# A key maximum over the partitions: by a spread matmul and a VectorE pass, in place of GpSimd's partition operation

### Which function is being tuned?

```python
def _gat(inp, adj_mask, W, a):
    h = inp @ W
    f1 = h @ a[:F_, 0]
    f2 = h @ a[F_:, 0]
    e = leaky_relu(f1[:, :, None] + f2[:, None, :], 0.2)
    if adj_mask is not None:
        e = where(adj_mask[None] > 0, e, NEG_INF)
    return elu(softmax(e, axis=2) @ h)

out = relu(x @ mlp1_w + mlp1_b)                  # x: 16 x 1024 x 256
residual = out
out = elu(_gat(relu(out), None, W_fc, a_fc)) + residual
out = relu(out @ mlp2_w + mlp2_b)
residual = out
out = elu(_gat(relu(out), adj, W_hand, a_hand)) + residual
x = layernorm(x + relu(out))
```

### What does the change do?

GpSimd's `low2` step goes out. A new TensorE step `lspr`, straight ahead of `srow`, multiplies the 128 partition results, spread as weights, with the identity, so that every partition of PSUM bank 2 holds all 128. VectorE's `k2b` now waits for that matmul and reduces the row of 128 itself, with one wait of its own (`link`) between the reduction and the two operations that were there. Nothing else moves in the lists.

```diff
-        gath:5:1 gath:6:1 gath:7:1 rstd:1:2 low2:0:1 scat:0:0 ...
+        gath:5:1 gath:6:1 gath:7:1 rstd:1:2  scat:0:0 ...
-        mlp1:6:0 mlp1:7:0 krow:0:0 h:0:0 srow:0:1 krow:1:0 h:1:0 ...
+        mlp1:6:0 mlp1:7:0 krow:0:0 h:0:0 lspr:0:1 srow:0:1 krow:1:0 h:1:0 ...
-LINKS = {"gap": 2, "dsum": 3, "k2a": 3, "rows2": 5, "add": 5}
+LINKS = {"gap": 2, "dsum": 3, "k2a": 3, "k2b": 1, "rows2": 5, "add": 5}
-                    elif kind == "low2":
-                        wait(pool, low2_ready, T(1, 1, ahead))
-                        pool.sem_inc(waited_pool)
-                        pool.partition_all_reduce(low2_all[:], low2[:], P, ALL_MAX).then_inc(low2_shared, 1)
+                    elif kind == "lspr":
+                        wait(pe, low2_ready, T(1, 1, ahead))
+                        pe.matmul(ps[:, 2, 0:P], low2[:].to_broadcast([P, P]), ident[:], start=True, stop=True)\
+                          .then_inc(low2_spread, 1)
                     elif kind == "k2b":
-                        wait(dve, low2_shared, T(1, 1, ahead))
+                        wait(dve, low2_spread, T(1, 1, ahead))
+                        link(dve.tensor_reduce(low2_all[:], ps[:, 2, 0:P], AX.X, ALU.max))
                         dve.tensor_scalar(lift[:], low2_all[:], 1.0, None, ALU.add)
                         dve.tensor_scalar(key_pos[:], key2(1), low2_all[:], 1.0, ALU.add, ALU.add)\
                            .then_inc(pos_ready, 1)
```

More of the change, by code:

```diff
@@ L13 @@
 AX = mybir.AxisListType
-ALL_MAX = bass.bass_isa.ReduceOp.max
 P = 128
@@ L33 @@
         gden:2:1 gden:3:1 gden:4:1 gden:5:1 gden:6:1 gden:7:1 gath:0:1 gath:1:1 gath:2:1 rstd:0:2 gath:3:1 gath:4:1
-        gath:5:1 gath:6:1 gath:7:1 rstd:1:2 low2:0:1 scat:0:0 scat:1:0 scat:2:0 scat:3:0 scat:4:0 scat:5:0 scat:6:0
+        gath:5:1 gath:6:1 gath:7:1 rstd:1:2  scat:0:0 scat:1:0 scat:2:0 scat:3:0 scat:4:0 scat:5:0 scat:6:0
         scat:7:0 T:0:0 T:1:0 T:2:0 T:3:0 T:4:0 T:5:0 T:6:0 T:7:0 T:8:0 T:9:0 cum:0:0 T:10:0 T:11:0 T:12:0 T:13:0
@@ L43 @@
         mlp2:4:1 tr:6:1 mlp2:5:1 tr:7:1 xt:1:0 h2:4:1 h2:5:1 mlp2:6:1 mlp2:7:1 mlp1:4:0 h2:6:1 h2:7:1 mlp1:5:0
-        mlp1:6:0 mlp1:7:0 krow:0:0 h:0:0 srow:0:1 krow:1:0 h:1:0 frow:0:0 res:1:1 h:2:0 res:2:1 h:3:0 h:4:0 res:3:1
+        mlp1:6:0 mlp1:7:0 krow:0:0 h:0:0 lspr:0:1 srow:0:1 krow:1:0 h:1:0 frow:0:0 res:1:1 h:2:0 res:2:1 h:3:0 h:4:0 res:3:1
         h:5:0 aspr:0:1 bspr:0:1 h:6:0 h:7:0 turn:0:0 att2:0:1 att2:1:1 att2:2:1 att2:3:1 att2:4:1 att2:5:1 att2:6:1
@@ L305, in build @@
             sem("rsum2_ready"), sem("added"), sem("moments_ready"), sem("var_ready"), sem("shift_ready"))
-        sums_ready, step_ready, low2_shared, rstd_ready = (
-            sem("sums_ready"), sem("step_ready"), sem("low2_shared"), sem("rstd_ready"))
+        sums_ready, step_ready, low2_spread, rstd_ready = (
+            sem("sums_ready"), sem("step_ready"), sem("low2_spread"), sem("rstd_ready"))
         class Turn:
```

### Where does the old version spend its time?

The page is one execution under the profiler, slowest core; times in us unless marked ns, Lnnn a source line. Parts: engine busy times, 40 slices in busy tenths (PEclk is TensorE's granted clock), DMA queues, the critical chain, the costliest instruction groups (busy, mean ns, idle before and its releaser), DMA issues.

```text
span 2679.5 us, 32150 instructions
## 1 busy us (share of the span) xinstructions
PE 2230.0 (83%) x9424; PEld 1630.7 (61%) x9424; DVE 1383.4 (52%) x2783; ACT 1346.9 (50%) x2172; POOL 606.8 (23%) x815
## 2 busy tenths in 40 slices
PE   4778898887979989797997879799788987979664
PEld 3456575665747566574756657476574756658353
DVE  5236473554626356563635647265563635656345
ACT  2343654645455464645546364465545546464533
POOL 1221312122131312313132231302213121231300
PEclk6889999998989989898998989899898998999877
DMA  4252614326251442625245261432625144262410
GB/s 145 102 165 79 201 49 156 110 99 193 75 169 71 139 151 94 192 79 160 76 127 168 86 196 64 150 101 98 192 75 182 64 136 149 94 193 79 146 62 24
DMA packets 210683, 327.61 MB, mean 122 GB/s; under 512 B 35602, under 2 KB 118290, under 8 KB 210580
## 3 DMA queue, kind: packets, MB, share of 16 engines
q1 hardware_dynamic: 177812, 225.69, 26.1%
q0 software_dynamic: 32768, 100.88, 11.2%
HBM read 175.31 MB, written 151.20 MB: 122 GB/s over the span
## 4 chain that ended last, share of the span: by engine, by line
PE 54%; DMA 24%; issue 10%; DVE 6%; SPq 2%; POOL 2%; ACT 2%; POOLq 0%; DVEq 0%; ACTq 0%
DMA got<-sums,split_i 13%; PE ps L646 8%; PE ps L651 5%; PE ps L715 5%; PE ps L668 4%; PE ps L627 4%; PE ps L625 4%; PE ps L626 4%; DMA h_sorted<-sorted_rows 4%; PE ps L679 3%; DMA sums<-s_out 3%; PE ps L705 2%; DMA sorted_rows<-hrow,rank_i 2%; DMA out_dram<-y 2%; PE ps L588 2%
## 5 line engine op out<-in xcount | busy, mean ns | idle before, releaser
L715 PE MATMUL ps<-h,p 128*128 128x259 f32 x2048 | 467.0, 386 | 8.0 <-ACT p L844 5.0
L715 PEld LDWEIGHTS ps<-h,p 128*128 128x128 f32 x2048 | 391.5, 192 | 92.9 <-issue 28.8
L646 PE MATMUL ps<-h_sorted,steps 128*128 128x512 f32 x512 | 290.3, 677 | 111.6 <-POOL steps L510 109.5
L1058 DVE SCALAR_TENSOR_TENSOR p<-alpha,key_rest,beta 128x512 f32<-128x512 f32 x256 | 186.8, 746 | 315.3 <-PE ps L715 303.3
L798 ACT ACTIVATE s_out<-ps 128x512 f32<-128x512 f32 x256 | 152.0, 594 | 314.3 <-PE ps L651 171.2
L668 PE MATMUL ps<-post,w_sb 128*128 128x256 f32 x1024 | 242.1, 385 | 22.2 <-DVE post L1019 22.2
L492 POOL DMA_INDIRECT sorted_rows<-hrow,rank_i x128 | 154.0, 1203 | 458.0 <-DVE rank_i L989 346.5
L646 PEld LDWEIGHTS ps<-h_sorted,steps 128*128 128x128 f32 x512 | 103.5, 216 | 245.6 <-POOL steps L510 136.3
L510 POOL TENSOR_SCALAR steps<-tri,e_key 128x128 f32<-128x128 f32 x256 | 114.2, 449 | 604.0 <-PE ps L646 307.9
L668 PEld LDWEIGHTS ps<-post,w_sb 128*128 128x128 f32 x1024 | 192.0, 192 | 54.4 <-DVE post L1019 29.7
L651 PE MATMUL ps<-s_out,ident 128*128 128x512 f32 x448 | 218.2, 592 | 0.0
(11 more groups left out here) (142 smaller groups left out, 3837.3 us busy)
## 6 DMA issues: line engine op xcount, KB each, us to landing
sums<-s_out SPq DMA_DIRECT2D x256, 256.0 KB, 3.1
h_sorted<-sorted_rows SPq DMA_DIRECT2D x64, 513.0 KB, 6.2
act_rows<-act_f SPq DMA_DIRECT2D x128, 256.0 KB, 2.4
resid<-act_rows SPq DMA_DIRECT2D x64, 512.0 KB, 6.9
x_in<-x_dram SPq DMA_DIRECT2D x32, 512.0 KB, 4.0
y<-x_dram SPq DMA_DIRECT2D x32, 512.0 KB, 4.0
out_dram<-y SPq DMA_DIRECT2D x32, 512.0 KB, 4.4
adj_in<-adj_dram SPq DMA_DIRECT2D x8, 512.0 KB, 3.4
```

Of the source, the lines that this page charges most:

```text
L646: pe.matmul(acc, steps[:, n % 4, :], h_sorted[:, k, 0:H], start=True, stop=(n < 2))\
L715: last = pe.matmul(ps[:, q, 0:H2 + 1], p[:, n % RING, block_of(q)], h2[:, j, 0:H2 + 1], start=(j == 0), stop=(j == NT - 1))
L1058: dve.scalar_tensor_tensor(p[:, n % RING, :], alpha[:, nodes(h)], key_rest[:, j:j + 1], beta[:, nodes(h)], ALU.add, ALU.max).then_inc(p_to ...
```

### How long did it take before?

| | |
|---|---|
| time, median of 3 runs | 2670.68 us (2670.05 to 2681.89) |
| the profiled execution: its time, its span | 2681.2 us, 2679.5 us |
| TensorE matmul busy (PE) | 2230.0 us, 83% |
| VectorE busy (DVE) | 1383.4 us, 52% |
| ScalarE busy (ACT) | 1346.9 us, 50% |
| GpSimd busy (POOL) | 606.8 us, 23% |
| chain that ended last | PE 54%, DMA 24%, issue 10%, DVE 6%, SPq 2%, POOL 2%, ACT 2% |
| GpSimd's partition operation, L534 | x16, 377 ns the median one, 375 to 807 |

### What happened to the run time?

The kernel now needs 4.2% less time.

| | before | after |
|---|---|---|
| time, median of 4 runs | 2673.36 us | 2564.06 us |
| lowest and highest run | 2670.05 to 2681.89 | 2557.16 to 2566.86 |
| span of the profiled execution | 2679.5 us | 2555.4 us |
| ratio of the times | | 0.9583, 95% interval 0.9551 to 0.9614 |

A forecast was written before the change was run, and what follows sets the result against it. The prediction had TensorE reaching the key spread straight from dense matmul work, with no slack behind it: 2670.7 us + 20 (15 graphs times 1.35) - 6 (last graph) = 2684.7; it said 2685, 8 times in 10 between 2674 and 2694.

The forecast's parts named there:

- round trip: Middle graphs: spread matmul on TensorE, reduction on VectorE, then back to TensorE, which stands still; key spread 1.3 to 1.4 us later.
- frees nothing there: Middle graph: lifted keys ready at 1314.04, just ahead of the spread at 1314.22, so removing GpSimd's partition operation gains nothing.
- The reduction: VectorE's reduction of 128 elements, after the spread matmul and before TensorE's key spread: about 0.29 us.
- The last graph: Kernel's end, partition results to spread: nothing covers GpSimd's 7.5 us; the new way takes about 1.5, so 6 us come back.
- The net price of the round trip: Whole kernel: 20 us lost over 15 graphs at 1.35 each, less 6 us regained in the last graph.
- The strongest way to the other side: Each graph's 1.35 us mostly taken up in later waits for gathers and loads; with the last graph's gain, 2665 us.

### Why was the prediction wrong?

The prediction saw 2685 us, slower by the new round trip; measured were 2564.06 against 2673.36 us, 4.2% faster.

**The main cause** of the measured outcome: with the partition operation, GpSimd changed its program back only at the next ordinary tensor operation (two MODIFY_POOL_CONFIG entries, and 6.7 us until that operation started in a middle graph). This was the first `steps` operation of each graph, which builds weights for TensorE, and TensorE was waiting for it. In 15 graphs it came 6.9 to 7.7 us after its input in place of 0.2. TensorE's wait for it was 109.5 us before and 14.1 after, and the matmuls behind the gap ran in part at the lower clock level (a granted clock of 0.71 on average over 5.8 us, in place of 1.00) and took 33 us more over the kernel. The kernel before, with no more than one small tensor operation added straight behind the partition operation, so that the change back falls into idle time, took 2544.21 us. The changed kernel, with the partition operation put back and its result read by nobody, took 2702.22 us; with that small operation behind it, 2563.14 us. The changed kernel with nothing but a delay of 9.5 to 9.8 us ahead of `steps` (6.9 in the first graph) took 2733.02 us.

**The step that failed** is "So removing the partition operation frees nothing there; GpSimd has no work again until its scatter at 1335.96". It put the gain in a middle graph at nothing, because the result came in time and GpSimd's next work was far off, and so it closed GpSimd's account with the result of the operation. The scatter was indeed not held up: no configuration entries stand before it. They stand before the next tensor operation, 46 us after the partition operation's end in a middle graph (1313.72 to 1359.5), and there they cost TensorE 95 us of waiting over the kernel. The page before had the sign: the line of the products behind `steps` with 109.5 us of idle time put down to `steps`, which the prediction does not mention, and 10% "issue" in the chain. GpSimd's own idle time before `steps`, 283.9 us in 16 times put down to "issue" (its ordinary idle time is in it too), points to the place, and the configuration entries at that line to the reason.

**The round trip** (1.3 to 1.4 us in each of 15 graphs) was there, a little shorter: the masked maxima began 1.2 us later in 14 of the 15 graphs, 1.6 in one. TensorE stood still at the key spread for 0.7 us a graph, 11.4 in all. The reduction took 0.29 us, as estimated.

**The last graph** gained 6.2 us from the partition results to the spread (7.5 us before, 1.3 after); 6 was said.

**The net price of the round trip** was put at 14 us (20 - 6). Pairs of kernels that differ in it, with the change of program at the same place within a pair, give more: 20 us between the kernel before with the small operation added (2544.21) and the changed kernel (2564.06), 19 between that first one and the changed kernel with both the partition operation and the small operation in it (2563.14), and 27 between the kernel before (2675.64, measured beside it) and the changed one with the unread partition operation (2702.22). The traces of the kernels before and after show 12 us net (15 times 1.2, less 6.2); the other 7 to 15 us were not traced to a place and stay open. Runs of one kernel differ by 7 to 23 us here, so the size is uncertain as well.

**The strongest way to the other side** that the prediction named, slack that takes up the round trip (2665 us), was not what happened either: the delay of the masked maxima was there, and the time fell for a reason that it did not name.

### What carries over to other kernels?

An operation that makes its engine change its program can cost twice, and the second time at another place: here by the next ordinary operation, 46 us later. Look for the configuration entries and for "issue" in front of an operation that has its input. Where the special operation is worth keeping, put a small ordinary one right behind it while the engine is idle: here that gave 2544 us, against 2564 for replacing it and 2676 for leaving it.

Before a change is priced at its own place, ask the trace for the largest wait of the engine that bounds the kernel, and follow it to the engine that the change relieves.

### What did the runs show of the hardware that was not expected?

- GpSimd's configuration entries for the way back stand at the next tensor operation, once its input is ready, not behind the partition operation. Eight indirect DMAs ran between the two with no such entry. In the kernel before, the way to the partition operation took 5.6 to 6.2 us from the entries to its start, the way back 6.7 to 7.5.
- TensorE's granted clock after idle time: behind 5.08 us without a matmul it was 0.50, the lower level of 1.2 GHz, from 1368 to 1370 us and back at 1.00 from 1371 us; behind 8.90 us it was 0.50 over the following 6 us. Ten products then took 6.25 and 7.51 us in place of 4.46. The Trainium skill, page "TensorE: Matmul & The Clock Gate", Part 1, says that the clock of an idle array falls to half; the 0.50 agrees.
- Small GpSimd additions ran three times as long beside VectorE's passes. In the changed kernel with a delay put ahead of `steps`, the 25 equal additions that made up the delay (128x2, each waiting for the one before) took 6.79 us in the first graph, with VectorE idle, and 9.66 in a middle graph. There VectorE ran two-input passes back to back from 1402.23 to 1406.97 us, and the additions in that stretch took 0.58 to 0.74 us each; those before and behind it took 0.20. So the delay came out longer than planned. The line of the additions in the middle of those passes, and in the first graph:

```profile
L510 POOL TENSOR_TENSOR pool_dead<-tri,ident x5: 583/584/586, 1403.1 to 1405.8; 128x2 f32<-128x2 f32 x5
L510 POOL TENSOR_TENSOR pool_dead<-tri,ident x25: 196/196/198, 114.3 to 120.9; 128x2 f32<-128x2 f32 x25
```
